# Pool splits the next head's maxima ahead of a later head's loads, and sends their row between the loads of its two tiles

**Trace summary.** The page is one execution under the profiler, slowest core; times in us unless marked ns, Lnnn a source line. Parts: engine busy times, 40 slices in busy tenths (PEclk is TensorE's granted clock), DMA queues, the critical chain, the costliest instruction groups (busy, mean ns, idle before and its releaser), DMA issues.

```text
span 1476.6 us, 24634 instructions
## 1 busy us (share of the span) xinstructions
PE 1347.6 (91%) x9496; PEld 801.1 (54%) x9496; DVE 1040.7 (70%) x1333; ACT 849.1 (58%) x1585; POOL 622.4 (42%) x967
## 2 busy tenths in 40 slices
PE   6977899999999998698996999989999999999898
PEld 5876733443443345565654898743434333335698
DVE  6656577997997977736553565889989989963532
ACT  3425437887886884232332662338878878856442
POOL 3544615543443534521225343837545445434120
PEclk9889967998997998899998999979999999969999
DMA  7010723543443421100000002534334434311101
GB/s 265 1 4 14 237 93 78 145 121 80 111 113 90 111 52 50 62 0 1 1 1 29 1 1 94 184 101 104 88 83 100 102 104 122 101 34 31 44 15 44
DMA packets 76279, 111.11 MB, mean 75 GB/s; under 512 B 20500, under 2 KB 49942, under 8 KB 75766
## 3 DMA queue, kind: packets, MB, share of 16 engines
q0 software_dynamic: 30944, 51.42, 14.7%
q1 hardware_dynamic: 44500, 57.29, 12.2%
q10 hardware_dynamic: 720, 0.83, 0.2%
HBM read 77.09 MB, written 27.66 MB: 71 GB/s over the span
## 4 chain that ended last, share of the span: by engine, by line
PE 67%; POOL 10%; DVE 9%; issue 3%; DMA 2%; ACT 2%; SPq 0%; POOLq 0%
PE PS L931 19%; PE PS L1147 17%; PE PS L436 7%; PE PS L438 7%; PE PS L437 7%; POOL arena_r L1026 4%; POOL arena_r L1024 3%; PE PS L435 3%; PE PS L1437 2%; DVE nmx L1094 1%; PE PS L1130 1%; PE PS L1137 1%; PE PS L1479 1%; POOL arena_r L1029 1%; DVE stats L310 1%
## 5 line engine op out<-in xcount | busy, mean ns | idle before, releaser
L1094 DVE TENSOR_REDUCE nmx<-PS 128x1 f32<-128x1024 f32 x512 | 624.4, 1224 | 96.5 <-PE PS L931 80.7
L1206 ACT ACTIVATE arena<-PS 128x512 f32<-128x512 f32 x1024 | 555.9, 595 | 165.2 <-PE PS L1130 165.2
L931 PE MATMUL PS<-arena_r 49*128 49x512 f32 x1024 | 401.9, 476 | 9.3 <-DVE nmx L1094 7.0
L1130 PE MATMUL PS<-arena_r 51*128 51x512 f32 x1024 | 397.8, 470 | 0.0
L1147 PE MATMUL PS<-arena,Vc 128*32 128x256 f32 x4096 | 363.2, 429 | 2.4
L931 PEld LDWEIGHTS PS<-arena_r 49*128 49x128 f32 x1024 | 165.0, 199 | 227.1 <-issue 201.5
L1024 POOL DMA_DIRECT2D arena_r<-pqk x256 | 128.8, 503 | 222.9 <-PE PS L1130 218.7
L1147 PEld LDWEIGHTS PS<-arena,Vc 128*32 128x32 f32 x4096 | 114.6, 149 | 186.7 <-ACT arena L1206 131.5
L1130 PEld LDWEIGHTS PS<-arena_r 51*128 51x128 f32 x1024 | 162.6, 196 | 10.6 <-ACT arena L1206 9.1
L1026 POOL DMA_DIRECT2D arena_r<-pqk x256 | 125.7, 491 | 1.6 <-issue 1.6
L415 POOL TENSOR_TENSOR hT_r<-hT,hT_r 128x512 fp32r<-128x512 f32 x48 | 63.2, 1322 | 140.1 <-ACT hT_r L407 139.2
(11 more groups left out here) (189 smaller groups left out, 2183.0 us busy)
## 6 DMA issues: line engine op xcount, KB each, us to landing
arena_r<-pqk POOLq DMA_DIRECT2D x256, 128.0 KB, 2.9
pqk<-arena_r SPq DMA_DIRECT2D x32, 512.0 KB, 3.9
arena_r<-pqk POOLq DMA_DIRECT2D x256, 64.0 KB, 2.9
od<-OE SPq DMA_DIRECT2D x64, 128.0 KB
Vc<-arena SPq DMA_DIRECT2D x64, 64.0 KB, 3.3
aux<-od SPq DMA_DIRECT2D x16, 256.0 KB
aux<-rd SPq DMA_DIRECT2D x16, 256.0 KB
X<-in_x SPq DMA_DIRECT2D x4, 512.0 KB, 6.6
```

The lines of the kernel that those rows point to most:

```text
L931: last = nc.tensor.matmul(bank(max_bank(g) + half), QS_r[0:MAX_ROWS, s, t * P:(t + 1) * P], KS_r[0:MAX_ROWS, s, half * CW:(half + 1) * CW] ...
L1094: nc.vector.tensor_reduce(nmx[:, g // TT % 4, g % TT:g % TT + 1], bank2(max_bank(g)), AX.X, ALU.max, negate=True).then_inc(S["max_used"], 1)
L1130: nc.tensor.matmul(bank(b), KS_r[rows_, s, t * P:(t + 1) * P], QS_r[rows_, s, half * CW:(half + 1) * CW], start=True, stop=True).then_inc( ...
L1206: nc.scalar.activation(PT[:, u % 4, half * CW:(half + 1) * CW], bank(item % RING), ACT.Exp, scale=HEADS[L]["scale"]).then_inc(S["ring_used ...
```

**Timings so far.**

| | before |
|---|---|
| median of 3 runs | 1484.27 us (1475.84 to 1488.26) |
| the profiled execution's own time | 1478.42 us |
| its span in the profile | 1476.6 us |
| TensorE matmul busy | 1347.6 us, 91% |
| VectorE busy | 1040.7 us, 70% |
| ScalarE busy | 849.1 us, 58% |
| Pool busy | 622.4 us, 42% |
| TensorE's mean granted clock | 0.931 |
| the chain that ended last | PE 67%, Pool 10%, DVE 9% |

**Computes.**

```python
# layer 1 (heads of 16 from D = 256)
energy = jnp.einsum('bhqd,bhkd->bhqk', q, k)
att = jax.nn.softmax(energy, axis=-1) / D ** 0.5
out = jnp.einsum('bhqk,bhkd->bhqd', att, v)
...
# layer 3 (q and k rotated, mask over the keys)
scores = jnp.einsum('bhqd,bhkd->bhqk', q, k) / np.sqrt(HD).astype(np.float32)
scores = jnp.where(attn_mask[:, None, None, :], scores, -jnp.inf)
attn = jax.nn.softmax(scores, axis=-1)
out = jnp.einsum('bhqk,bhkd->bhqd', attn, v)
```

**Modification.**

`stack` is parted in two: the four loads of the query tile (`stack_rows` with 0), then the function given as `between`, then the four loads of the key tile and, in layer 3, the mask row. In the loop over heads the split of head e + 1 now comes ahead of the loads of head e + 3, and `max_row(e + 1)` is passed as `between`. No instruction is added or left out; only Pool's order differs. Heads 4 to 31 of each layer have their loads in this loop.

```diff
+        def stack_rows(pool, L, e, qk):
+            s = e % LDS
+            dst = (QS_r, KS_r)[qk]
+            for g in (0, GROUP):
+
+                pool.dma_start(dst[g:g + PARTS * HD, s, :], PQK[qk, e].rearrange("d s t -> (d s) t")
+                               ).then_inc(S[f"stack_{s}"], 16)
+                pool.dma_start(dst[g + PARTS * HD:g + STACK * HD, s, :], PQK[qk, e, :, qk, :]
+                               ).then_inc(S[f"stack_{s}"], 16)
+
-        def stack(pool, L, e):
+        def stack(pool, L, e, between=None):
...
             if e >= LDS:
                 pool.wait_ge(*at("ring_full", L, RING_AT[TT * (e - LDS) + TT - 1, 1] + 1))
-            for qk, dst in ((0, QS_r), (1, KS_r)):
-                for g in (0, GROUP):
-
-                    pool.dma_start(dst[g:g + PARTS * HD, s, :], PQK[qk, e].rearrange("d s t -> (d s) t")
-                                   ).then_inc(S[f"stack_{s}"], 16)
-                    pool.dma_start(dst[g + PARTS * HD:g + STACK * HD, s, :], PQK[qk, e, :, qk, :]
-                                   ).then_inc(S[f"stack_{s}"], 16)
+            stack_rows(pool, L, e, 0)
+            if between:
+                between()
+            stack_rows(pool, L, e, 1)
             if L == "l3":
                 pool.dma_start(KS_r[ROW_MASK::GROUP, s, :], MD[e:e + 1, :].to_broadcast([2, T])
                                ).then_inc(S[f"stack_{s}"], 16)
...
             for e in range(NH):
-                if LDS <= e + 3 < NH:
-                    stack(pool, L, e + 3)
+
                 if e + 1 < NH:
                     split_max(e + 1)
+                if LDS <= e + 3 < NH:
+                    stack(pool, L, e + 3, lambda: max_row(e + 1))
+                elif e + 1 < NH:
                     max_row(e + 1)
                 if 1 <= e <= NC:
                     add_row(pool, SITE[L], e - 1, row)
```

**Forecast.** TensorE sets the pace in both attention stages, about 10.4 us a head; Pool matters only where TensorE waits for it. Saving 28 x 0.21 = 6 us in layer 3, nothing in layer 1, gave 1479 us, between 1470 and 1488.

**Effect.** Run time went up by 4.0%.

| | before | after |
|---|---|---|
| median | 1480.72 us (4 runs, 1475.84 to 1488.26) | 1541.11 us (4 runs, 1536.01 to 1550.36) |
| span of the profiled execution | 1476.6 us | 1534.2 us |
| TensorE's mean granted clock | 0.931 | 0.898 |

The kernel became slower: ratio 1.0396, 95% interval 1.0345 to 1.0448, some 60 us.

A forecast was written before the change was run, and what follows sets the result against it.

The forecast's parts named there:

- The split ahead of the loads frees the transposition: Layer 3 heads: split ends near 1064.5 instead of 1065.44, TensorE's wait goes; period 10.65 us before, 10.44 in layer 1.
- Layer 1 gains nothing: Layer 1 heads: the transposition at 403.24 shows no wait for Pool, so the earlier split saves no time there.
- the gain is 6 us: Layer 3: 28 heads with such loads, each saving the 0.21 us the late split cost, 6 us in all.
- The loads fit by 1.2 us, the row by more: Layer 3 head: loads land at 1072.5, wanted about 1073.7; row sent near 1066.5, wanted near 1071.1.
- the way to the other side: Layer 3: row queues behind query loads or key loads take 4.3 us; 28 stalls of 0.8 us, 1500 us; slower chance 0.08.

The follow-up runs named there:

- the first three experiments: From the kernel after: split moved back behind query loads, 1464.02 us; row in SyncE's queue, 1557.29 us. From the kernel before: row sent later by four additions, 1502.06 us.

**Why the prediction was wrong.**

I forecast 1479 us and no change; the kernel took 1541.11 us, 4.0% longer. The main cause: the change put four query loads of 64 to 128 KB directly ahead of the 8 KB row of maxima, and where SyncE moves weights, head outputs and sums at the same time, the row then lands up to 7.3 us after its issue instead of at most 4.1. TensorE waits for it at the start of a head, 29.6 us in all, and after the long ones of these waits its clock falls from 2.4 to 1.2 GHz (granted 1.00 to 0.50) for a while. What shows it is a run that kept the change whole and only let SyncE's extra transfers wait until the row had landed: the longest landing was 4.8 us, TensorE's products waited 0.2 us, and the kernel took 1453.37 us, 0.9816 of the time before.

**The split ahead of the loads frees the transposition.** Right. TensorE's transposition of the maxima had waited for Pool in layer 3, and the forecast was a head period of 10.44 instead of 10.65 us. It became 10.42 us in the undisturbed heads. Over the whole kernel the products' waits for the split went from 15.4 to 1.0 us.

**"Layer 1 gains nothing" and the gain is 6 us.** Wrong in size, too low in both layers. Of the 15.4 us that the products had waited at the transposition, 4.7 lie in three waits of layer 1 and 10.7 in layer 3, where four of the 25 waits took 1.0 to 2.5 us and the others 0.15 to 0.4. One head taken for all of a layer did not show the long ones. One source of them is that Pool now and then pauses by itself between two loads, and before the change the split stood behind that pause. The kernel before, Pool, then TensorE, in layer 1:

```profile
331.37 0.48 POOL L1026 DMA_DIRECT2D arena_r<-pqk  x1
333.88 0.49 POOL L1024 DMA_DIRECT2D arena_r<-pqk  x1 [2.03 <-issue]
...
336.37 0.28 PE L1137 MATMUL PS<-ident,msplit 128*16 128x128 f32 x1 [1.83 <-POOL msplit L1230]
```

TensorE waited 1.83 us there, and its clock was halved from 337.5 to 347.7 us. With SyncE's transfers out of the way the head loops are 32 us shorter than before (652 against 684 us). Not all of that is the change's gain. Layer 1 begins at half clock in both kernels, until 238.5 us before and until 209.8 us in that run, with no wait of the products for the split or the row between; by the price worked out below these 29 us make some 12 of the 32. The postponing of SyncE's transfers may have its own part too, as it was not run on the kernel before.

**The loads fit by 1.2 us, the row by more.** This step failed, and the outcome with it. The load part held: TensorE's products waited only 2.3 us for query and key loads. The row was to go out 4.6 us before TensorE wanted it, and its landing got no number of its own: it was left as it had been (median 2.1 us in layer 3 before), and the loads that were to stand ahead of it were left out of the reckoning. In quiet heads it took 4.2 us, which is all there is: a row issued at 398.70 landed 4.2 us later and kept a weight load of TensorE waiting 0.4 us. The row's slack was gone before any collision. The forecast even named the row behind the query loads as the way to the other side, with a small chance, and mis-sized it: 0.8 us in each layer 3 head, 1500 us. In truth the products of most heads did not stall at all, and 13 heads over both layers stalled by 1.1 to 2.8 us.

**What the loads do to the row.** Leaving Pool's queue does not help: with the row sent from SyncE's queue, behind SyncE's own transfers, TensorE's products waited 38.8 us for it and the kernel took 1557.29 us (1530.7 to 1594.65). What counts is the bytes of the loads in flight. With the four query loads cut to 4 KB each, a kernel that leaves out most of the query tile, the time was 1459.68 us. With the split moved back behind the query loads, so that they were over 4 us old when the row went out, it was 1464.02 us, and the row landed in 2.1 us. With the key loads behind the row cut instead it was 1506.86 us, still 1.6% above the kernel before: they add to the loss, and are not needed for it. The Trainium skill, page "DMA: Bandwidth & Descriptors", section "Queues, rings and completion order", says that each DMA engine takes turns between the queues it has work for, and that a completion increment lands only after every earlier write from that engine, across its queues. By that rule a small transfer still waits for what is in flight when it is moved to another queue, and the run with the row in SyncE's queue agrees, with its 38.8 us; no run here tells the turns from the order of completion.

**Lateness alone is not it.** With the old order and the row merely held back by 2.35 us, so that it arrived as late as the median after the change, the kernel was slower by 1.4% (0.6 to 2.2). The other part of the 4.0% is the spread: landings of 5 to 7.3 us where Pool's loads and SyncE's transfers meet. Without these, when SyncE's transfers waited for the row, the median landing was still 3.9 us and the loss was gone.

**The clock.** The forecast had no term for it, and it is the largest. A head takes 17.7 us at half clock (after the change the split of one head starts at 420.27 us and that of the next at 437.95) and 10.42 us at full clock, so a microsecond at half clock loses 1 - 10.42 / 17.7 = 0.41 us. Twice the missing part of the granted clock gives the time at half clock: in the two head loops 2 x (0.08 + 0.06) x 342 = 96 us before, and 2 x (0.15 x 380 + 0.11 x 360) = 193 us after. The 97 us more lose some 40 us. The waits for the row add 29.6 us, and the waits at the transposition that went take 14.4 us off: 55 us together, against 57.6 us between the spans. Layer 1's slow beginning went the other way, with 24 us less of half clock after the change (until 214.4 us instead of 238.5), so that more than 97 us came in the rest of the loops. That the clock falls after these waits is read from the times. After the change the products waited 1.97 us to 415.65, 2.73 us to 460.30 and 2.54 us to 509.6, and half-clock stretches began at 415.8, 460.2 and 511.4 us. No run held the clock fixed, so the split into 40 and 15 us is worked out and not isolated.

**What to carry to other kernels.**

A small transfer that a busy engine waits for takes its landing time from what is in flight when it goes out, and here moving it to the other queue in use did not change that. So before loads are moved next to it, add up the slack again with that in. Look at the slowest heads and at what the other queues do in them, not at one typical period: here the median row still fitted, and the tail cost 4%. If a reordering is right in the quiet stretches and wrong elsewhere, holding back the transfers it collides with can turn it into a gain; here from 1.04 to 0.98 of the time before.

**What the runs showed of the hardware.**

The half-clock stretches outlast their cause by far. After a wait of 2.73 us TensorE ran at half clock from 460.2 to 497.7 us, though it was busy without a break; the kernel after, by stretches:

```profile
480.00:490.00 10.00, 10.00 (x57) 3.47 (x53) 5.37 (x5) 4.84 (x10) 4.92 (x11) 0.50 0.45 98
```

Other falls lasted only 3.4 us, as the one from 511.4 to 514.8 us after a wait of 2.54 us; nothing in these runs tells what decides it. Single executions differ with it: the kernel before took 1466.12 us at a mean granted clock of 0.941 and 1507.03 us at 0.911, the ends of the seven runs beside the first three experiments.

Pool pauses by about 2 us between two load issues at a few places of a run, with nothing in the profile that it waits for, as at 331.9 us above. It is not explained here.
